# When the SyncE queue issues the later input transfers of a two-layer expert kernel

## The chip, the cores and the metric

The kernel runs on one core of a Trainium2 chip. The metric is device time in microseconds (us), the median of three runs. All inputs come from HBM over one DMA queue that the SyncE engine (SP) fills; the output goes back over the same queue.

## What is computed

Eight blocks of 128 tokens with 512 features each pass two layers of the same kind, and the result is added to the input. A layer multiplies by a 512x512 weight matrix and adds a low-rank part: eight experts of rank 16, of which two per token are chosen by router scores and weighed by a softmax over the two. The first layer adds a bias of 5 to the score of one expert per block; the second adds a bias vector to its output.

```
base = einsum('btd,od->bto', x, W)
logits = einsum('btd,ed->bte', x, Wr) + 5.0 * one_hot(language)
weights = softmax(top_k(logits, 2))
h = einsum('btd,erd->bter', x, A)
y = base + 2.0 * einsum('bter,bte,eor->bto', h, gates, B)
...
out = x + ffn(y)      # the same form with W_base, b_base, W_router, A, B of the second layer
```

Everything is float32.

## The kernel before

Because both layers are linear except for the gates, the kernel first multiplies the weights of the two layers together on the chip, and then sends the tokens once through the product. Every float32 operand is split into a high part (`_h`, a copy rounded to float32r, made mostly by ScalarE) and a low part (`_l`, the rest, made by VectorE with a subtraction, the helper `lo`, L325). Every product is three TensorE multiplications: high by high, high by low and low by high (`product`, L500 to L502, or L618, L621 and L622 in the first stage).

The order of the work is written out by hand, engine by engine, in five programs (`sync_program`, `gpsimd_program`, `scalar_program`, `vector_program`, `tensor_program`). They meet only through semaphores.

**Stage A** needs the tensor `s1`. It holds four row blocks (k from 0 to 3, `KC` of them), each 128 partitions by 1032 columns of float32: the first 392 columns (`RA`) are a part of the second layer's weights, the other 640 (`S1W`) are five blocks of first-layer weights. For each k TensorE runs five multiplications of high parts (L618), then ten with low parts (L621, L622); for the last k it is `product` at L625. Row block 0 comes in two transfers of 520 and 512 columns, row block 1 in two of 648 and 384 columns, row blocks 2 and 3 in one transfer each. That list is `S1_LOADS`; each transfer has its own semaphore `in_s1[n]`. `S1_CASTS` is the list of the seven pieces in which ScalarE makes the high parts (L251) and VectorE the low parts (L425).

**Stage B** multiplies the five blocks of `s1` by `m2b` (512 KB, split at L254 and L429), with `product` at L633. **The small sums** multiply the tokens `xt` by the small combined weights, for which `m1` (272 KB) and both halves of `xt` (1024 KB each) are needed; VectorE waits for both halves at L443 before its first sum at L444 and then makes the low parts of half 0 (two pieces, L445 and L446) and half 1 (L456, L462). After that VectorE works through sums, low parts and the gates of the first layer (L358 to L400) to the transposes of TensorE at L588. The rest is the large token products, the second layer's gates, and the output, which SP sends in nine transfers (L179).

**The SyncE program** issues in this order: the six transfers of `s1` (L166), `m2b` (L167), `m1` (L168), `ids` (4 KB, L169), the two halves of `xt` (L171), `b2` (256 KB, L172), `bias` (2 KB, L173), and then the outputs, each behind a wait for its result. Before the change it waits for nothing until the first output. No other engine issues a DMA.

TensorE begins with seven multiplications of a constant (L607), which need no input, and then waits for the first piece of `s1`.

Of the kernel before, what the change touches and what calls it, by code (L numbers as in the profile page):

```python
# [62 lines left out]
def adaln_ffn(nc: bass.Bass, s1_d, xt_d, m1_d, m2b_d, b2_d, bias_d, ids_d, out_d):  # L63
# [6 lines left out]
    with ExitStack() as ctx:  # L70
# [3 lines left out]
        def sem(name):  # L74
            return ctx.enter_context(nc.semaphore(name))
# [56 lines left out]
        in_s1 = [sem(f"in_s1_{n}") for n in range(len(S1_LOADS))]  # L132
# [30 lines left out]
        def sync_program(sp):  # L163

            for n, (k, a, b) in enumerate(S1_LOADS):
                sp.dma_start(s1[:, k, a:b], s1_d[k, :, a:b]).then_inc(in_s1[n], 16)  # L166
            sp.dma_start(m2b, m2b_d).then_inc(in_m2b, 16)  # L167
            sp.dma_start(m1[:], m1_d).then_inc(in_m1, 16)  # L168
            sp.dma_start(ids[:], ids_d).then_inc(in_ids, 16)  # L169
            for h in range(HALVES):  # L170
                sp.dma_start(xt[:, h], xt_d[h]).then_inc(in_x[h], 16)  # L171
            sp.dma_start(b2[:], b2_d).then_inc(in_b2, 16)  # L172
            sp.dma_start(bias[:], bias_d).then_inc(in_bias, 16)  # L173
            for n, (_, h, j, _, a, b) in enumerate(FINALS):
                if n < LAST_TWO:
                    sp.wait_ge(z_out, n + 1)
                else:
                    sp.wait_ge(z_out_a, n - LAST_TWO + 1)
                sp.dma_start(out_d[h, j, :, a:b], result[:, h, j, a:b]).then_inc(stored, 16)  # L179
            sp.wait_ge(stored, 16 * len(FINALS))  # L180
# [316 lines left out]
        def tensor_program(pe):  # L497
# [198 lines left out]
            for n in range(LAST_TWO, len(FINALS)):  # L696
                pe.wait_ge(p4_plus, n - LAST_TWO + 1)
                lora1(n)
                lora2(n)

        sync_program(nc.sync)
        gpsimd_program(nc.gpsimd)
        scalar_program(nc.scalar)
# [38 lines left out]
```

## Time and profile before

| | us |
|---|---|
| median of 3 runs (lowest, highest) | 73.29 (72.56, 73.4) |
| the profiled execution | 73.07 |
| its span in the profile | 71.8 |
| PE busy | 68.4 (95%) |
| weight loads (PEld) busy | 59.9 (83%) |
| VectorE (DVE) busy | 51.1 (71%) |
| ScalarE (ACT) busy | 32.8 (46%) |
| GpSimd (POOL) busy | 10.9 (15%) |

The span runs from the first recorded instruction to the last; the profiled execution's own time is 1.27 us longer, what lies around the span. The DMA engines are busy at the start, up to about 16 us, and again at the very end, for the output. The granted clock of TensorE is 1.00 in every stretch asked for.

### The profile page before, as it was taken

What the parts mean: (1) busy time and instruction counts of PE and PEld (TensorE: products, weight loads), DVE (VectorE), ACT (ScalarE), POOL (GpSimd) and SP (SyncE); (2) the same over time, 40 slices, a digit from 0 to 9 for tenths busy, and PEclk for the clock granted to TensorE, in tenths of its full rate; (3) what the DMA queues carried; (4) which work ended last, traced back from release to release, by engine and by line L of the source; (5) the groups of instructions that cost most, each with busy time, mean ns of one, the idle gap of its engine ahead of it and who ended that gap; (6) DMA issues with size and microseconds to landing.
All of it is one profiled execution on the core that took longest, in us unless ns stands there. A gap on an engine that the chain in (4) does not pass through costs nothing.

```text
span 71.8 us, 1111 instructions
## 1 busy us (share of the span) xinstructions
PE 68.4 (95%) x399; PEld 59.9 (83%) x399; DVE 51.1 (71%) x127; ACT 32.8 (46%) x59; POOL 10.9 (15%) x15
## 2 busy tenths in 40 slices
PE   5989999999999999999999999999999999999970
PEld 2259999999999999999888888877888787888960
DVE  0071689459999999999999882796887524069940
ACT  5165675389989994496534235030024080000050
POOL 4000000000000000000000009970000399400000
DMA  0899999980000000000000000000000000007877
GB/s 8 281 280 366 417 420 418 429 313 22 0 0 0 0 5 0 0 0 0 0 0 9 0 0 0 0 0 5 0 0 0 0 9 0 0 0 292 331 295 251
DMA packets 3173, 7.45 MB, mean 104 GB/s; under 512 B 608, under 2 KB 992, under 8 KB 2912
## 3 DMA queue, kind: packets, MB, share of 16 engines
q1 hardware_dynamic: 3168, 7.38, 27.5%
q8 instruction: 3, 0.05, 0.3%
q14 instruction: 2, 0.02, 0.1%
HBM read 5.28 MB, written 2.10 MB: 103 GB/s over the span
## 4 chain that ended last, share of the span: by engine, by line
PE 91%; DMA 4%; ACT 1%; issue 0%
PE ps L500 25%; PE ps L502 24%; PE ps L501 24%; PE ps L618 5%; DMA s<-in_s 4%; PE ps L621 4%; PE ps L622 4%; PE ps L588 2%; PE ps L598 2%; ACT s_h L251 1%; PE ps L600 1%; ACT xt L311 1%
## 5 line engine op out<-in xcount | busy, mean ns | idle before, releaser
L192 POOL TENSOR_TENSOR xt<-xt,s 128x512 f32<-128x512 f32 x8 | 10.0, 1288 | 50.4 <-DVE gated L400 50.4
L325 DVE TENSOR_TENSOR s_l<-s,s_h 128x1024 fp32r<-128x1024 f32 (+5 forms) x11 | 10.0, 936 | 2.8 <-ACT s_h L251 2.8
L247 ACT COPY s<-ps 128x512 f32<-128x512 f32 x8 | 4.7, 586 | 15.0 <-PE ps L502 15.0
L500 PE MATMUL ps<-cw,xt_h 128*128 128x272 f32 x32 | 9.3, 290 | 0.0
L501 PE MATMUL ps<-cw,xt_h 128*128 128x272 f32 x32 | 9.2, 288 | 0.0
L502 PE MATMUL ps<-cw,xt_l 128*128 128x272 f32 x32 | 9.2, 287 | 0.0
L415 DVE SCALAR_TENSOR_TENSOR xt<-ps,bias,xt 128x512 f32<-128x512 f32 x7 | 4.9, 748 | 3.4 <-PE ps L502 3.4
L251 ACT CAST s_h<-s 128x256 fp32r<-128x256 f32 (+4 forms) x7 | 4.5, 669 | 3.9 <-DMA s<-in_s 3.8
L501 PEld LDWEIGHTS ps<-cw,xt_h 128*128 128x128 f32 x32 | 6.0, 189 | 0.0
L502 PEld LDWEIGHTS ps<-cw,xt_l 128*128 128x128 f32 x32 | 6.0, 188 | 0.0
L500 PEld LDWEIGHTS ps<-cw,xt_h 128*128 128x128 f32 x32 | 6.0, 188 | 0.0
L501 PE MATMUL ps<-m2b_l,s_h 128*128 128x256 f32 x20 | 5.6, 281 | 0.0
L500 PE MATMUL ps<-m2b_h,s_h 128*128 128x256 f32 x20 | 5.6, 281 | 0.0
L502 PE MATMUL ps<-m2b_h,s_l 128*128 128x256 f32 x20 | 5.6, 279 | 0.0
L311 ACT ACTIVATE xt<-ps,bias 128x256 f32<-128x256 f32 x2 | 0.9, 474 | 10.0 <-PE ps L502 10.0
L224 ACT CAST s_h<-s 128x1024 fp32r<-128x1024 f32 x4 | 4.2, 1058 | 1.9 <-DVE s L331 1.9
L621 PE MATMUL ps<-s_l,s_h 128*128 128x392 f32 x15 | 5.1, 340 | 0.0
L622 PE MATMUL ps<-s_h,s_l 128*128 128x392 f32 x15 | 5.1, 340 | 0.0
L325 DVE TENSOR_TENSOR xt_l<-xt,xt_h 128x1024 fp32r<-128x1024 f32 x4 | 4.8, 1222 | 0.0
L502 PE MATMUL ps<-s_h,mt_l 128*128 128x512 f32 x12 | 4.7, 395 | 0.0
L500 PE MATMUL ps<-s_h,mt_h 128*128 128x512 f32 x12 | 4.7, 394 | 0.0
L501 PE MATMUL ps<-s_l,mt_h 128*128 128x512 f32 x12 | 4.7, 391 | 0.0
(121 smaller groups left out, 171.5 us busy)
## 6 DMA issues: line engine op xcount, KB each, us to landing
xt<-in_xt SPq DMA_DIRECT2D x2, 1024.0 KB, 9.6
out<-xt SPq DMA_DIRECT2D x7, 256.0 KB, 2.0
s<-in_s SPq DMA_DIRECT2D x2, 516.0 KB, 5.9
m2b<-in_m2b SPq DMA_DIRECT2D x1, 512.0 KB, 7.1
s<-in_s SPq DMA_DIRECT2D x1, 324.0 KB, 4.6
m<-in_m SPq DMA_DIRECT2D x1, 272.0 KB, 7.3
s<-in_s SPq DMA_DIRECT2D x1, 260.0 KB, 2.8
s<-in_s SPq DMA_DIRECT2D x1, 256.0 KB, 3.0
```

The source lines that it names most:

```text
L192: nc.gpsimd.tensor_tensor(result[:, h, j, :], result[:, h, j, :], terms[:, n, :], ALU.add).then_inc(x_plus, 1)
L224: nc.scalar.copy(xs_h[:, n - 1], xs[:, n - 1]).then_inc(s_hi, 1)
L247: nc.scalar.copy(terms[:, n, :], ps[:, bank, :]).then_inc(term_out, 1)
L251: nc.scalar.copy(s1_h[:, k, a:b], s1[:, k, a:b]).then_inc(s1_hi, 1)
L325: return nc.vector.tensor_tensor(out, whole, hi.bitcast(f32), ALU.subtract)
L415: nc.vector.scalar_tensor_tensor(result[:, h, j, a:b], ps[:, bank, a:b], bias[:, j:j + 1], result[:, h, j, a:b], ALU.add, ALU.add).then_in ...
L500: nc.tensor.matmul(out, lhs[0], rhs[0], start=start, stop=False, skip_group_check=again)
L501: nc.tensor.matmul(out, lhs[0], rhs[1], start=False, stop=False, skip_group_check=again)
L502: return nc.tensor.matmul(out, lhs[1], rhs[0], start=False, stop=stop, skip_group_check=again)
L618: nc.tensor.matmul(ps[:, d, 0:RA], weight(k, d)[0], m2a(k)[0], start=k == 0, stop=False)
L621: nc.tensor.matmul(ps[:, d, 0:RA], weight(k, d)[0], m2a(k)[1], start=False, stop=False)
L622: nc.tensor.matmul(ps[:, d, 0:RA], weight(k, d)[1], m2a(k)[0], start=False, stop=False)
```

## The change

Two waits are added to the SyncE program. The first stands before each of the issues of row blocks 2 and 3 and waits for the first transfer of `s1` (the first 520 columns of row block 0); it is written inside the loop and so runs for row block 2 alone. The second stands before `m2b`, and so before all that is issued after it, and waits for the third transfer of `s1` (the first 648 columns of row block 1). No transfer, size or order is changed.

```
             for n, (k, a, b) in enumerate(S1_LOADS):
+                if k == 2:
+                    sp.wait_ge(in_s1[0], 16)
                 sp.dma_start(s1[:, k, a:b], s1_d[k, :, a:b]).then_inc(in_s1[n], 16)
+
+            sp.wait_ge(in_s1[2], 16)
             sp.dma_start(m2b, m2b_d).then_inc(in_m2b, 16)
             sp.dma_start(m1[:], m1_d).then_inc(in_m1, 16)
             sp.dma_start(ids[:], ids_d).then_inc(in_ids, 16)
```

## Rows read from the trace of the kernel before

**Rows 1.** The page: busy time of engines, and the chain that ended last by engine.

```profile
PE 68.4 (95%) x399; PEld 59.9 (83%) x399; DVE 51.1 (71%) x127; ACT 32.8 (46%) x59; POOL 10.9 (15%) x15
...
PE 91%; DMA 4%; ACT 1%; issue 0%
```

**Rows 2.** Timeline of SP: start, duration, engine, line, operation, count.

```profile
0.74 2.75 SPq L166 DMA_DIRECT2D s<-in_s  x6
3.53 0.43 SPq L167 DMA_DIRECT2D m2b<-in_m2b  x1
5.16 1.45 SPq L171 DMA_DIRECT2D xt<-in_xt  x2
7.13 0.45 SPq L173 DMA_DIRECT2D bias<-in_bias  x1
```

**Rows 3.** Timeline of ACT: casts of `s1` and `m2b`; in brackets the idle time before, releaser.

```profile
3.59 1.32 ACT L251 CAST s_h<-s 128x392 fp32r<-128x392 f32 x3 [1.57 <-DMA s<-in_s]
6.27 1.15 ACT L251 CAST s_h<-s 128x648 fp32r<-128x648 f32 x2 [1.36 <-DMA s<-in_s]
8.11 1.06 ACT L251 CAST s_h<-s 128x1032 fp32r<-128x1032 f32 x1 [0.69 <-DMA s<-in_s]
9.39 1.06 ACT L251 CAST s_h<-s 128x1032 fp32r<-128x1032 f32 x1 [0.22 <-DMA s<-in_s]
10.65 1.14 ACT L254 CAST m2b_h<-m2b 128x512 fp32r<-128x512 f32 x2 [0.20 <-DMA m2b<-in_m2b]
13.74 0.49 ACT L215 CAST cw<-ps 128x392 fp32r<-128x392 f32 x1 [1.95 <-PE ps L502]
```

**Rows 4.** DMA issues: KB each, median us from issue to landing.

```profile
xt<-in_xt SPq DMA_DIRECT2D x2, 1024.0 KB, 9.6
s<-in_s SPq DMA_DIRECT2D x1, 516.0 KB, 5.5
m2b<-in_m2b SPq DMA_DIRECT2D x1, 512.0 KB, 7.1
s<-in_s SPq DMA_DIRECT2D x1, 260.0 KB, 2.8
s<-in_s SPq DMA_DIRECT2D x1, 256.0 KB, 3.0
```

**Rows 5.** Line L171 (xt): issue to landing.

```profile
DMA to landing us min/median/max: 8.7/9.6/10.4
```

**Rows 6.** Stretches: length, busy time by engine, clock, DMA share, GB/s.

```profile
0.00:1.60 1.60, 0.83 (x3) 0.30 (x4) 0.00 (x0) 0.87 (x1) 0.82 (x7) 1.00 0.00 0
1.60:1.80 0.20, 0.20 (x2) 0.13 (x1) 0.00 (x0) 0.20 (x1) 0.00 (x0) 1.00 0.75 83
1.80:3.60 1.80, 1.80 (x5) 0.44 (x3) 0.01 (x1) 0.23 (x2) 0.00 (x0) 1.00 0.89 278
3.60:5.40 1.80, 1.47 (x4) 1.04 (x4) 1.37 (x4) 1.22 (x3) 0.00 (x0) 1.00 0.93 280
5.40:7.20 1.80, 1.80 (x11) 1.80 (x11) 0.31 (x2) 0.93 (x2) 0.00 (x0) 1.00 0.98 368
7.20:9.00 1.80, 1.80 (x12) 1.80 (x11) 1.21 (x2) 1.11 (x2) 0.00 (x0) 1.00 1.03 418
```

**Rows 7.** DMA packets by size, stretch from 0 to 4.5 us.

```profile
DMA packets 368, 0.74 MB, mean 164 GB/s; under 512 B 32, under 2 KB 32, under 8 KB 368
```

**Rows 8.** Timeline of DVE, from the low parts of row blocks 2 and 3 on.

```profile
9.27 2.52 DVE L325 TENSOR_TENSOR s_l<-s,s_h 128x1032 fp32r<-128x1032 f32 x2 [0.86 <-ACT s_h L251]
11.70 1.29 DVE L325 TENSOR_TENSOR m2b_l<-m2b,m2b_h 128x512 fp32r<-128x512 f32 x2
18.27 1.22 DVE L328 TENSOR_TENSOR s<-xt 128x1024 f32<-128x1024 f32 x1
26.94 1.22 DVE L325 TENSOR_TENSOR xt_l<-xt,xt_h 128x1024 fp32r<-128x1024 f32 x1
41.44 1.29 DVE L400 TENSOR_TENSOR gated<-small,gate 128x512 f32<-128x512 f32 x2
```

**Rows 9.** Timeline of PE: the first and the second group of high-part multiplications.

```profile
4.25 1.74 PE L618 MATMUL ps<-s_h 128*128 128x392 f32 x5 [0.33 <-ACT s_h L251]
5.83 0.34 PE L621 MATMUL ps<-s_l,s_h 128*128 128x392 f32 x1
7.61 1.05 PE L618 MATMUL ps<-s_h 128*128 128x392 f32 x5
8.50 0.34 PE L621 MATMUL ps<-s_l,s_h 128*128 128x392 f32 x1
```

**Rows 10.** Timeline of PEld: weight loads that first need a late operand.

```profile
10.99 0.19 PEld L621 LDWEIGHTS ps<-s_l,s_h 128*128 128x128 f32 x1
12.77 0.19 PEld L500 LDWEIGHTS ps<-s_h 128*128 128x128 f32 x1
28.57 0.19 PEld L500 LDWEIGHTS ps<-cw,xt_h 128*128 128x128 f32 x1
42.88 0.14 PEld L588 LDWEIGHTS ps<-ident,gated 128*128 128x128 f32 x1
```

More of the change, by code:

```diff
@@ L165, in sync_program @@
             for n, (k, a, b) in enumerate(S1_LOADS):
+                if k == 2:
+                    sp.wait_ge(in_s1[0], 16)
                 sp.dma_start(s1[:, k, a:b], s1_d[k, :, a:b]).then_inc(in_s1[n], 16)
+            sp.wait_ge(in_s1[2], 16)
             sp.dma_start(m2b, m2b_d).then_inc(in_m2b, 16)
```

## The prediction, made before the result was known

> **What bounds the kernel now.** I read the page first. TensorE is busy for 68.4 us of 71.8, and the chain that ended last is PE for 91%, DMA for 4% and ACT for 1% [rows 1]. The 4% is one piece, 0.04 x 71.8 = 2.9 us: the first transfer, issued at 0.74 and landed just before ACT's first cast at 3.59 [rows 2, 3]. So DMA sets the end only until 3.6 us; from 4.25 on TensorE carries it. Next I read TensorE's own start. Its first five multiplications run from 4.25 to the next group at 5.83, 1.58 us; the same five for row block 1 take 7.61 to 8.50, 0.89 us [rows 9]. From 5.40 on PE is busy in whole stretches [rows 6]. The one place in which an earlier input could help is therefore 1.58 - 0.89 = 0.69 us wide. Everything else that the change can do is a loss: it can only make TensorE wait where it now does not.
>
> **What the change does to the issues.** The six issues of s1 take 2.75 us [rows 2], so about 0.46 us each, at 0.74, 1.20, 1.67, 2.13, 2.60 and 3.06. The first four don't move. Block 2 now waits for the landing at 3.59: it moves from 2.60 to about 3.6, block 3 from 3.06 to 4.1. The second wait ends with the third transfer, at 6.27 [rows 3]. m2b moves from 3.53 to 6.3, by 2.75 us, and behind it on the same queue m1, ids, both halves of xt, b2 and bias move by as much; the last of them, bias, from 7.13 [rows 2] to 9.9. Nothing else stands on SP behind these waits until the first output, dozens of us later, and no other engine issues DMAs. A wait itself costs its engine nothing here but the time until it is released.
>
> **Does the stream of bytes notice?** The first bytes flow between 1.60 and 1.80 [rows 6], about 1.0 us after the first issue at 0.74. I take 1.05 us from an issue to the point where its bytes can flow. When does the stream need them? Transfers 1 to 4 hold 260 + 256 + 324 + 192 = 1032 KB, or 1057 kB. By 3.60 us 0.2 x 83 + 1.8 x 278 = 517 kB have flowed, by 5.40 us 1021, by 7.20 us 1683, by 9.00 us 2436 [rows 6].
> - Block 2 is needed at 1057 kB: (1057 - 1021) / 368 = 0.1, so at 5.5. It is ready at 3.6 + 1.05 = 4.65. Margin 0.85 us.
> - Block 3 is needed at 1585 kB, at 6.9; ready at 4.1 + 1.05 = 5.15.
> - m2b is needed at 2114 kB: 7.2 + 431 / 418 = 8.2; ready at 6.3 + 1.05 = 7.35. Margin 0.85 us, the smallest with that of block 2.
> - m1 (at 2638 kB, 9.5) is ready at 6.8 + 1.05 = 7.85; the halves of xt, issued at 7.9 and 8.6, are ready at 9.0 and 9.7, needed from 10.1 and 12.7.
>
> So the stream never runs dry, and each landing stays where it is: cost 0. This rests on transfers being served one after the other, so that a later issue neither slows an earlier transfer nor lands later itself. One row bears on that. The fourth transfer is the only early one with rows under 2 KB (384 columns, 1536 B); it is issued at 2.13, yet by 4.5 us no packet between 512 B and 2 KB has moved: the counts under 512 B and under 2 KB are both 32 [rows 7]. It waited at least 2.4 us where the first waited 1.0. Bytes of a later transfer do not push in ahead.
>
> **What a late landing would cost**, to price the other cases. Block 2's low part is ready at 9.27 + 2.52 / 2 = 10.53 and TensorE wants it at 10.99: slack 0.46. Block 3's is ready at 11.79, wanted at 12.77: slack 1.0. m2b's low part ends at 12.99, before ACT can go on at 13.74: slack 0.75. xt lands at 5.16 + 8.7 to 5.9 + 10.4, at about 16.3 for the later half [rows 5]; VectorE reaches it at 18.27: slack 1.9. VectorE's own chain has slack too: the low part of the last token piece is ready at 28.16 and wanted at 28.57 (0.4 us), the first gated block at 41.44 + 0.65 = 42.1 and wanted at 42.88 (0.8 us) [rows 3, 8, 10]. These are the covers under which the forecast of nothing lies; if they go, the price is the excess over them.
>
> **The sum.** Gain at the start: between 0 and 0.69 us. Transfer 2 lands at 1.20 + 3.0 = 4.2 [rows 4], before the casts that it feeds, which run without a break behind it from 3.59 (1.32 us for three, [rows 3]), and the added waits hold back only issues from 2.60 on. The third reading of the gap is TensorE itself: all five have the granted clock 1.00 in the page's measure [rows 6], yet they take 1.74 us together against 1.05 later [rows 9], so part of the 0.69 is slow multiplications, not missing input. I take 0. Loss: between 0 and 1.1 (below); I take 0, being nearest to the row on the 1.0 us start. 73.07 + 0 = 73.07 for the profiled execution; the median of the runs shown is 0.22 above it, so I put **73.2 us**.
>
> **A rule against this change.** The issue row [rows 4] shows 2.8 us from issue to landing for the first transfer, of which 260 KB at about 280 GB/s is 0.95, so some 1.9 us are not bytes. The Trainium skill, DMA: Bandwidth & Descriptors, section Rules for kernel authors, says to issue a DMA early and wait for it late, so that its fixed set-up cost overlaps. By that rule holding transfers back exposes this cost, and the sum would be that of the first rival below; by the rows of the stream it is still overlapped by the bytes ahead.
>
> **Rival 1, slower: every landing moves as its issue does.** Mechanism: the time from issue to landing (5.5 for block 2, 7.1 for m2b, [rows 4]) stays, because it is latency and not queueing. Place: blocks 2 and 3 land 1.0 later, m2b and what follows 2.75 later. Block 2: 1.0 - 0.46 = 0.55 us stall of TensorE at 11. m2b would land at 13.4; its two casts and low parts end at 15.3 or so, ACT goes on at 15.3 instead of 13.74, and VectorE's chain is 1.57 late. At 28.6 that is 1.57 - 0.4 = 1.15 us of stall in all (the 0.55 is in it); at 42.9 it is 0.8, already covered. Time 73.07 + 1.1 = 74.2, 1.5% slower. It decides once a landing is later than its slack above. Against it: 5.5 and 7.1 us for similar sizes, beside 2.8 for the first, are queueing by their growth. Half of it (only m2b's part, or only block 2's) gives 73.5 to 73.7. Chance of this family 10%. Over 74.5, the 2% bound, it would need a further mishap: 2%.
>
> **Rival 2, faster: the first four transfers are freed of company.** DMA moves only 278 and 280 GB/s up to 5.4 us and 418 later [rows 6]. If issues of blocks 2, 3 and m2b between 2.6 and 3.9 are what holds it down, transfers 2 to 4 land some 0.3 us sooner. Bound: the 0.69 us of the gap, 73.07 - 0.69 = 72.4; likelier 0.2, 72.9, since only transfer 2 feeds that gap. For it: the low rate with a DMA share near 0.9. Against it: shorter rows explain the rate as well, and the order of packets [rows 7]. Chance 15%, nearly all within 2%.
>
> **Rival 3: it does nothing because nothing is held.** If the first landing came before 2.60, the first wait would be empty. It comes at 3.59, so this is excluded in the trace; the waits do hold SP, the forecast is that no one notices.
>
> **How the numbers follow.** Forecast of no effect (73.0 to 73.4 with the spread of runs) 73%, rival 2 15%, rival 1 family 10% plus 2% beyond. A change of under 2% (1.47 us) counts as none, about what a measurement of this kernel can tell. Nothing in rival 2 reaches 2%: 2% chance left for a gain from something unseen. Slower by over 2%: 3%. Same: 95%. The range takes the runs' own spread (72.56 to 73.4), rival 2's likely value and rival 1's half: **72.5 to 73.9**.
>
> **What the changed profile should show.** SP's issues of s1 in two parts, four from 0.74, two from 3.6, then m2b at 6.3 and bias near 9.9. ACT's casts still at 8.1, 9.4 and 10.65 within 0.2, the DMA rate between 5.4 and 16 us without a hole, TensorE's first weight load of low parts of block 2 still at 11.0. Issue to landing shrinks to about 4.4 for block 2 and m2b, and 6.9 for xt. The prediction is wrong if a stretch after 4.6 us has a DMA share well below 1, if TensorE idles after 5.8, or if the casts of 8.11 and 10.65 move by more than 0.5.

## The result, and the profile after

The changed kernel is slower by half a per cent: 73.53 us median (72.64 to 73.87, 22 runs) against 72.88 (72.56 to 73.4, 22 runs), a ratio of 1.0051 with a 95% interval of 1.0028 to 1.0074, so 0.2 to 0.55 us. The medians lie 0.65 us apart, because the ratio leaves out every run more than 1.5% above the fastest of its kernel, three of the changed kernel's 22. Twelve of these 22 runs are slower than the slowest of the kernel before. Two later measurements of the same kernel gave 1.0023 (0.9985 to 1.0062) and 1.0045 (1.0011 to 1.0079).

The forecast was 73.2 in a range of 72.5 to 73.9. The time lies in the range; the forecast of no effect does not hold. The 73.2 started from a median of three runs, 73.29, where 22 runs give 72.88, so it lies nearer to the measured 73.53 than the forecast change of 0 deserves.

The profiled execution of the changed kernel is, by chance, the fastest of its 22 (72.64 us). It shows the moved issues, but the loss has to be looked for in another one. The page's first lines, whose busy times answer to [rows 1], and its DMA rates in slices of 1.78 us:

```profile
span 71.3 us, 1111 instructions
...
PE 68.0 (95%) x399; PEld 59.4 (83%) x399; DVE 51.1 (72%) x127; ACT 32.8 (46%) x59; POOL 10.9 (15%) x15
...
GB/s 6 300 258 330 386 385 401 423 395 88 0 0 0 0 5 0 0 0 0 0 0 9 0 0 0 0 0 5 0 0 0 0 9 0 0 0 301 330 294 252
```

The SyncE timeline of the same execution, where [rows 2] had m2b at 3.53, xt at 5.16 and bias at 7.13:

```profile
3.43 0.81 SPq L168 DMA_DIRECT2D s<-in_s  x2
5.92 0.33 SPq L171 DMA_DIRECT2D m2b<-in_m2b  x1
7.24 1.09 SPq L175 DMA_DIRECT2D xt<-in_xt  x2
8.86 0.50 SPq L177 DMA_DIRECT2D bias<-in_bias  x1
```

The first row is blocks 2 and 3: the wait runs ahead of block 2 alone and ends at 3.43 with the first landing, and block 3 follows on the queue; SP waited 0.9 us there and 1.7 us ahead of m2b. ScalarE's casts, whose idle time before ends with a landing, answer to [rows 3]:

```profile
5.93 1.15 ACT L255 CAST s_h<-s 128x648 fp32r<-128x648 f32 x2 [1.08 <-DMA s<-in_s]
8.17 1.06 ACT L255 CAST s_h<-s 128x1032 fp32r<-128x1032 f32 x1 [1.10 <-DMA s<-in_s]
9.46 1.06 ACT L255 CAST s_h<-s 128x1032 fp32r<-128x1032 f32 x1 [0.23 <-DMA s<-in_s]
10.72 1.15 ACT L258 CAST m2b_h<-m2b 128x512 fp32r<-128x512 f32 x2 [0.20 <-DMA m2b<-in_m2b]
```

Row block 1's first part landed at 5.93 here, 6.27 in before; block 2 landed at 8.17, 8.11 in before. So all landings ahead of block 2 were early in this execution, and block 2 was not: it came 2.24 us behind block 1's first part instead of 1.84. TensorE's weight loads show how little was left. The first row is VectorE's, the other two are loads:

```profile
9.33 2.52 DVE L329 TENSOR_TENSOR s_l<-s,s_h 128x1032 fp32r<-128x1032 f32 x2 [1.26 <-ACT s_h L255]
9.69 0.90 PEld L622 LDWEIGHTS ps<-s_h 128*128 128x128 f32 x5
10.62 0.19 PEld L625 LDWEIGHTS ps<-s_l,s_h 128*128 128x128 f32 x1
```

The low parts of block 2 were ready at 9.33 + 2.52 / 2 = 10.59, and the first load that needs them stands at 10.62 (10.99 in [rows 10]): the 0.46 us of slack is spent.

One landing behind the second wait was late even here: the later half of xt, issued at 7.90, landed 9.3 us later at 17.2, where before it was 16.4. VectorE's 1.9 us of slack covered it.

### The profile page after: what moved, and what is told of

It reads as the page before. It is cut to its first block, busy times and chain, and to the rows that moved or that the text cites. A ratio compares the mean times of both kernels' runs of the same rounds, so it can differ in the third digit from the quotient of the medians.

```text
span 71.3 us, 1111 instructions
## 1 busy us (share of the span) xinstructions
PE 68.0 (95%) x399; PEld 59.4 (83%) x399; DVE 51.1 (72%) x127; ACT 32.8 (46%) x59; POOL 10.9 (15%) x15
## 4 chain that ended last, share of the span: by engine, by line
PE 90%; DMA 4%; ACT 1%; SPq 1%; issue 0%
PE ps L504 25%; PE ps L506 24%; PE ps L505 24%; DMA s<-in_s 4%; PE ps L622 4%; PE ps L626 4%; PE ps L625 4%; PE ps L592 2%; PE ps L602 2%; PE ps L604 1%; ACT xt L315 1%; ACT s_h L255 1%; SPq L168 1%
```

## Where the loss is: another execution of the changed kernel

A third measurement of the changed kernel (h3_both_waits_third, ratio 1.0045) left a profile that shows the loss, 73.73 us (its twelve runs have a median of 73.48). Its ScalarE timeline:

```profile
5.63 1.15 ACT L255 CAST s_h<-s 128x648 fp32r<-128x648 f32 x2 [0.68 <-DMA s<-in_s]
9.27 1.05 ACT L255 CAST s_h<-s 128x1032 fp32r<-128x1032 f32 x1 [2.49 <-DMA s<-in_s]
10.53 1.06 ACT L255 CAST s_h<-s 128x1032 fp32r<-128x1032 f32 x1 [0.22 <-DMA s<-in_s]
11.78 1.14 ACT L258 CAST m2b_h<-m2b 128x512 fp32r<-128x512 f32 x2 [0.18 <-DMA m2b<-in_m2b]
```

Block 1's first part is even earlier, at 5.63, but block 2 lands at 9.27, 3.64 us behind it, and blocks 3 and m2b follow 1.1 us later than in before. TensorE's weight loads of the same execution pay for it:

```profile
10.37 0.84 PEld L622 LDWEIGHTS ps<-s_h 128*128 128x128 f32 x5 [0.57 <-ACT s_h L255]
11.71 0.19 PEld L625 LDWEIGHTS ps<-s_l,s_h 128*128 128x128 f32 x1 [0.50 <-DVE s_l L329]
...
13.42 0.19 PEld L504 LDWEIGHTS ps<-s_h 128*128 128x128 f32 x1
```

It waits 0.57 us for the cast of block 2 and 0.50 us for its low part. In before neither waits. The five loads stand there at

```profile
10.11 0.90 PEld L618 LDWEIGHTS ps<-s_h 128*128 128x128 f32 x5
```

and the other two at 10.99 and 12.77 [rows 10], the last of them 0.65 us earlier than here. The whole execution took 73.73 - 73.07 = 0.66 us longer than the profiled one of before, so all that TensorE is late by at the start of block 3 reaches the end. The two waits make 1.07; about 0.4 is made good, 0.32 by an earlier end of row block 1 (the shorter start, below) and the rest by closer multiplications behind the waits. The stream of bytes in the same execution, with the columns of [rows 6]:

```profile
3.60:5.40 1.80, 1.42 (x6) 0.88 (x6) 1.34 (x4) 1.23 (x3) 0.00 (x0) 1.00 0.93 318
5.40:7.20 1.80, 1.80 (x12) 1.80 (x11) 0.99 (x2) 1.15 (x2) 0.00 (x0) 1.00 0.98 303
7.20:9.00 1.80, 1.80 (x12) 1.80 (x11) 0.57 (x2) 0.00 (x0) 0.00 (x0) 1.00 0.85 254
```

Before it was 280, 368 and 418 GB/s. While block 2 flows, the rate falls to 303 and 254 instead of rising, with the DMA engines marked busy for 0.98 and 0.85. The stream has no complete hole. What is late is a part of it: a transfer's semaphore rises by 16 in steps of one, and of block 2's steps in h3's trace twelve came by 7.34 us, one at 8.16 and the last three at 9.16 to 9.24. In before fourteen came by 7.59 and the last two at 8.08. The wait ends with the last step. Packets of 4128 bytes, which are those of blocks 2 and 3, take 0.16 us as a rule; eight of those that started between 6.1 and 7.8 us in h3 took 0.7 to 1.24 us, and none between 5 and 9 us in before took 0.7.

## The experiments

Ratios are against runs of the kernel before on the same chip, with 95% intervals.

**One wait at a time.** e1 keeps the first, e2 the second.

```
 e1:  for ...: if k == 2: sp.wait_ge(in_s1[0], 16)
-     sp.wait_ge(in_s1[2], 16)
 e2:
-     if k == 2: sp.wait_ge(in_s1[0], 16)
      sp.wait_ge(in_s1[2], 16)
```

> Only the wait before row blocks 2 and 3. The changed kernel is 0.5% slower (about +0.37 us). Theory A (row block 2 lands later, and its slack of 0.46 us ahead of TensorE's first weight load of its low parts is used up): all of the loss is here, +0.3 to +0.45 us against before, and this profile shows row block 2 landing 1.5 us or more after the second part of row block 1 where it was 1.27 us. Theory B (m2b and the tokens behind it come late and push VectorE's chain past its slack of 0.4 us at 28.6 us): 0 +- 0.1 us here. Theory C (the waits cost nothing, only the speed of the whole input stream differs): 0 +- 0.1 us here.

> Only the wait before m2b and all later inputs. Theory A: 0 +- 0.1 us against before. Theory B: +0.3 to +0.45 us, with VectorE's first sum of the tokens later than in before and a gap on TensorE near 23 or 28.6 us. Theory C: 0 +- 0.1 us.

e1: 1.0001 (0.9968 to 1.0033). e2: 1.001 (0.997 to 1.0049). Neither shows the loss. In e1's profile block 2 landed at 8.02, in e2's at 8.12. Taken alone this speaks against Theory A, so e1 was measured again:

> Only the first wait, again. Theory A: the whole loss of the changed kernel is here. Theory D: less than with both waits, because m2b's landing keeps its place and only block 2's slack is spent: 0 to +0.2 us. If it is 0 again and both waits together are at +0.3 or more, the two waits don't add up and the second one is needed for the loss.

f2: 1.0048 (1.0012 to 1.0083), 73.46 against 72.92 us, about as much as both waits together. Its profile has block 2 landing at 9.20 and TensorE waiting 0.6 us for its cast and 0.5 us for its low part. The same kernel thus gave 0.0 and 0.5%, and the two profiles differ in block 2's landing, 8.02 and 9.20. Theory D's 0 to 0.2 us was too low, Theory A's whole loss fits: the first wait alone can carry the loss, and it does so in a part of the executions.

The second wait alone, in e2, does move a landing. Block 2 was on time at 8.12, but m2b, issued at 6.08 instead of 3.53, came 0.7 us later than in [rows 3], and ScalarE waited for it:

```profile
11.35 1.14 ACT L256 CAST m2b_h<-m2b 128x512 fp32r<-128x512 f32 x2 [0.92 <-DMA m2b<-in_m2b]
```

In e4, below, with block 2 at 8.44, m2b came 1.2 us later, at 11.83. In e1 the late one is block 3, cast at 10.02 instead of 9.39. A late landing after a hold is thus not special to block 2; special to block 2 is that its slack is the smallest.

**More of the first wait.** It waits for the second transfer instead of the first.

```
-                    sp.wait_ge(in_s1[0], 16)
+                    sp.wait_ge(in_s1[1], 16)
```

> Both waits, but the first one waits for the second transfer, which landed 0.6 us after the first (4.18 against 3.57 us in before). Theory A: row block 2 lands another 0.5 to 0.6 us later and every bit of it reaches the end: +0.8 to +1.0 us against before, and a gap of 0.3 us or more on TensorE between the high and the low products of row block 2. Theory B: as the changed kernel, +0.37 us, since m2b's issue does not move. Theory C: 0 +- 0.1 us, or as the changed kernel.

The median is 74.33 us against 73.19 us, 1.1 us more, with 10 of 12 runs at 73.98 or above. The ratio, 1.0016, rests on three of the 12 and so leaves out the effect itself; the median is the number to read. Blocks 2 and 3 are issued at 4.16, and the profile (74.19 us) has block 2 at 9.74 in ScalarE's timeline:

```profile
9.74 1.05 ACT L255 CAST s_h<-s 128x1032 fp32r<-128x1032 f32 x1 [2.80 <-DMA s<-in_s]
```

and in that of the weight loads:

```profile
10.84 0.83 PEld L622 LDWEIGHTS ps<-s_h 128*128 128x128 f32 x5 [1.10 <-ACT s_h L255]
12.18 0.19 PEld L625 LDWEIGHTS ps<-s_l,s_h 128*128 128x128 f32 x1 [0.51 <-DVE s_l L329]
```

The issue is 0.7 us later than in the changed kernel. Its landing is 0.1 to 0.5 us later than the late ones there (9.20 to 9.60), and the loss by medians grows from 0.65 to 1.1 us. Theory A expected 0.8 to 1.0 us, B and C at most 0.37; 1.1 fits A alone.

**Block 2 not held.** Both waits stay, the first one a step later.

```
-                if k == 2:
+                if k == 3:
```

> Both waits, but row block 2 is issued at once and only row block 3 is held for the first landing. Theory A: row block 2 lands as before and row block 3 has 1.0 us of slack, so 0 to +0.1 us against before. Theory B: as the changed kernel, +0.37 us.

e4: 0.9973 (0.9944 to 1.0003), 72.95 against 73.19 us; block 2 landed at 8.44. The loss is gone although m2b and all behind it are held as in the changed kernel. A second measurement (k2, below) gave 1.0029 (0.9986 to 1.0072). Both intervals contain 1 and their mean is 1.000.

**The changed kernel and the kernel before, once more.**

> The changed kernel again, beside the other three on one chip. Theory A (held blocks land late and TensorE waits for block 2's parts) and theory D (several chains meet TensorE with almost no slack, above all ScalarE's copy of the fourth small sum at 31.6 us, so that a late m2b or a late block 2 both reach the end): +0.2 to +0.5 us against before. Theory C (no effect of the waits, the first measurement was the scatter of runs): within 0.1 us. A profile of a typical run should show either a wait of TensorE for block 2's casts near 10.6 us (A, D) or one at the seventh small sum (D alone).

> The kernel before itself, as a control: 0 within the interval by every theory. Its profile gives a second sample of all landings: if block 2 lands 1.2 to 1.3 us after the second part of row block 1 and the later half of xt near 16.4 us again, the later landings in the kernels with waits (17.0 to 17.6) come from the waits; if they scatter by 0.5 us or more, they need not.

f1: 1.0023 (0.9985 to 1.0062); its profile (73.75 us) has block 2 at 9.28 and TensorE waiting for it as in h3. f4: 1.0024 (0.9989 to 1.006), which is how far the kernel before differs from itself, and as much as f1: these two beside each other show no loss; its profile (73.07 us) has block 2 at 8.01 and the later half of xt at the same time as in before to within 0.1 us. So one measurement of 12 runs can't tell 0.3% apart, and the landings are the better witness than the medians.

**More of the second wait.** No first wait, and m2b waits for block 2.

```
-                if k == 2:
-                    sp.wait_ge(in_s1[0], 16)
-            sp.wait_ge(in_s1[2], 16)
+            sp.wait_ge(in_s1[4], 16)
```

> No first wait; m2b and what follows wait for the landing of row block 2 (8.1 us in before) instead of the first part of row block 1 (6.3). m2b can then flow at about 9.1 where the stream wants it at 8.2, so it and all behind it land about 1 to 1.5 us late, m2b near 12. Theory A: 0, since the row blocks are untouched. Theory D: VectorE's low parts of m2b end near 14.3 us, ScalarE's first cast of the products starts that much later, and ScalarE's copy of the fourth small sum comes 0.4 to 0.9 us later than TensorE wants it: +0.4 to +0.9 us, with a wait of TensorE for L232's line near 31.6 us.

f3: 1.0127 (1.0079 to 1.0175) of six runs. Here the stream did run dry. The stretches of the profile around m2b's issue, which stands at 8.04 on SP:

```profile
7.20:8.00 0.80, 0.80 (x4) 0.80 (x4) 0.62 (x2) 0.00 (x0) 0.00 (x0) 1.00 0.80 325
8.00:9.00 1.00, 1.00 (x6) 1.00 (x5) 0.00 (x0) 0.95 (x1) 0.00 (x0) 1.00 0.17 70
9.00:10.80 1.80, 1.80 (x12) 1.80 (x12) 1.58 (x2) 1.16 (x2) 0.00 (x0) 1.00 0.94 308
10.80:12.60 1.80, 1.80 (x12) 1.80 (x11) 0.97 (x2) 0.81 (x2) 0.00 (x0) 1.00 1.17 227
```

From 8.04 to 9.0 only the rest of block 3 flows, and m2b's first packet starts at 9.00, 1.0 us after the issue. This confirms the first-byte time that the prediction took from the start of the kernel; but after it the rate is 308 and 227 GB/s where before had over 400. m2b landed at 11.79, 3.7 us after its issue. The Trainium skill, DMA: Bandwidth & Descriptors, section Latency and other measured facts, puts the first byte of such a DMA at about 600 ns. The row has 1.0 us from the issue, and this one decides.

The expectation named ScalarE's copy of the fourth small sum as the place where a late m2b reaches the end. In before this copy ends at 31.20 + 0.38 and the weight load behind it stands at 31.62, so there is almost no slack. To test it the copy was moved ahead of the cast that waits for VectorE:

```
             take_small(2)
+            take_small(3)
             hi_s(3)
             hi_t(4)
-            take_small(3)
```

> As f3_second_wait_block2 (m2b and all behind it wait for row block 2's landing; 0.8 us slower than before), with ScalarE's copy of the fourth small sum moved ahead of the cast of the third token sum, which waits for VectorE. Theory D (the late m2b reaches the end through that copy, which TensorE awaits at the seventh small sum): the loss falls to +0.3 to +0.5 us, bounded by the next slacks of VectorE's chain (0.4 us at the fifth small sum, 0.8 at the transposes). If the loss goes another way, for example through a late start of the casts of the products themselves, it stays at +0.7 to +0.9.

> The kernel before with the same copy moved. In its profile TensorE loses only 0.04 us there, so 0 to -0.15 us; the gain can only come in runs whose start is early. If it is slower, the copy's place mattered for VectorE's chain.

> The changed kernel with the same copy moved. Theory A+ (the loss is TensorE waiting near 10 us for a block 2 that lands at 9.2 instead of 8.1 in part of the runs): the copy is no part of it, +0.2 to +0.4 us against before, as the changed kernel. Theory D with m2b's path as the main one: the loss falls to 0 +- 0.1.

g1 is f3 with the copy moved, g2 the kernel before and g3 the changed kernel. g1: 1.0082 (1.0011 to 1.0153), six runs. g2: 1.002 (0.9968 to 1.0072). g3: 1.009 (1.0028 to 1.0151). g1 and f3 overlap too widely to tell whether the copy was f3's path; that is left open. The profiles of f3 (74.65 us) and g1 (75.13 us) can't show it either, as both began with a long stretch of slow multiplications (last section). g3 is plain: the copy is no remedy for the changed kernel's loss. Its profile (74.08 us) has block 2 at 9.60, and TensorE waits 1.0 us for the cast and 0.5 us for the low part.

**Taking away TensorE's need for block 2.** In h1 (both waits) and h2 (none) the casts of blocks 2 and 3 read block 1.

```
-                act.wait_ge(in_s1[n], 16)
-                nc.scalar.copy(s1_h[:, k, a:b], s1[:, k, a:b]).then_inc(s1_hi, 1)
+                act.wait_ge(in_s1[min(n, 3)], 16)
+                nc.scalar.copy(s1_h[:, k, a:b], s1[:, min(k, 1), a:b]).then_inc(s1_hi, 1)
...                                              # VectorE's low parts in the same way
```

Both kernels leave out the use of blocks 2 and 3, which are still transferred; VectorE waits for them only ahead of its first token sum.

> Both waits, but the casts of row blocks 2 and 3 read row block 1's columns and no longer wait for blocks 2 and 3 to land; these two are still transferred, in the same order, and left unused, so part of the result is computed from the wrong rows. TensorE then depends on blocks 2 and 3 no more. Theory A+ (the loss of the changed kernel is the late landing of block 2, 3 behind it): the same time as h2_before_free within 0.1 us. Theory D (m2b and the tokens behind it carry the loss): 0.3 us or more above h2_before_free.

> The kernel before with the same substitution, as the partner of h1_both_waits_free: casts of blocks 2 and 3 from block 1's columns. Both theories: equal to before or up to 0.15 us below it, since TensorE hardly waits for block 2 there.

> The changed kernel once more, on the chip of the two above, so that the loss to be explained is measured beside them: +0.2 to +0.6 us against before. Its profile is a further sample of block 2's landing: near 8.1 us, or at 9.2 or later.

h1: 1.0036 (1.0 to 1.0071). h2: 1.0023 (0.9988 to 1.0058). Their medians are both 73.30 us; h3 beside them is 73.48. The difference between h1 and h2 is 0.1%, within the 0.1 us expected by A+, but the intervals alone would also allow most of h3's 0.45%. h1's profile says more than its median. Block 2 landed at 9.24 and m2b at 11.77, as late as in h3, and the execution still took only 73.15 us. What a late m2b and xt do once block 2 is out of the way is in its weight loads:

```profile
31.73 0.19 PEld L506 LDWEIGHTS ps<-cw,xt_h 128*128 128x128 f32 x1 [0.34 <-ACT small L236]
```

TensorE arrived early and waited 0.34 us for the copy of the fourth small sum. This load stands 0.11 us later than in before (31.62). So VectorE's and ScalarE's chain, held by the second wait, costs about 0.1 us against before in this execution; the 0.66 of h3 is block 2's.

**Was there a gain that a better hold keeps?** TensorE's first five multiplications were shorter in the held profiles. In the changed kernel's:

```profile
4.10 1.48 PE L622 MATMUL ps<-s_h 128*128 128x392 f32 x5 [0.18 <-ACT s_h L255]
5.42 0.34 PE L625 MATMUL ps<-s_l,s_h 128*128 128x392 f32 x1
```

From the first row to the second is 1.32 us, 1.58 in [rows 9]; the row of five itself is 1.48 us long, 1.74 in [rows 9] and 1.38 in h3. An eighth multiplication of the constant, to close the gap ahead of them, was tried on the kernel before (`WARMUPS = 8`):

> The kernel before with eight instead of seven multiplications of the constant at the start. The eighth fills TensorE's 0.33 us gap before its first real multiplication at 4.25. If the doubled duration of the first two to four real multiplications (667 against 340 ns), and the rare runs of 74.5 us and more, come from that gap, the median falls by up to 0.3 us and those runs vanish; if not, 0 or +0.1 us (the eighth ends up to 0.1 us after the first piece is ready).

g4: 1.0008 (0.9963 to 1.0052); its row of five is 2.02 us long. No gain. Then three kernels that don't hold block 2: k2 is e4 again, k1 is e4 with the early copy, k3 is k1 without the second wait.

> Row block 2 issued at once, row block 3 held for the first landing, m2b and later held as in the changed kernel, and ScalarE's copy of the fourth small sum moved ahead of the cast that waits for VectorE. In e4_hold_block3_only the start of TensorE was 0.45 us shorter than in before (first group of low products at 5.4 against 5.8) and 0.21 us was given back at that copy. If both hold, -0.2 to -0.4 us against before; if the early start is chance, 0 +- 0.15.

> e4_hold_block3_only again (it had 0.27% less than before, with an interval that touches 0). If the hold of block 3 helps the start and block 2 is not held, -0.1 to -0.3 us; if not, 0 +- 0.15.

> Only row block 3 held, for the first landing, with the copy moved and no wait ahead of m2b. m2b then lands as in before. If the short start comes from SP issuing nothing between 3.1 and 3.5 us, -0.2 to -0.4 us; if it needs the second wait, 0 +- 0.15.

k1: 1.0021 (0.9978 to 1.0064). k2: 1.0029 (0.9986 to 1.0072). k3: 1.0016 (0.9976 to 1.0056). The row of five is 1.63, 2.15 and 1.54 us long, and 1.38 in e4. Over all twenty profiles it is

| held for a landing | profiles | length of the five, us |
|---|---|---|
| blocks 2 and 3 | after, e1, f1, f2, g3, h1, h3, e3 | 1.38 to 1.52 |
| neither | before, f4, e2, f3, g1, g2, g4, h2 | 1.60 to 2.37 |
| block 3 alone | e4, k1, k2, k3 | 1.38 to 2.15 |

So the shorter start is hardly chance where block 2 is held: the eight such profiles all lie below the eight in which nothing is held ahead of m2b. It is the multiplications themselves that are shorter: the first two took 0.42 and 0.45 us in the changed kernel's profile and 0.67 and 0.64 in before. Where only block 3 is held, it comes in some executions. Why fewer issues before 3.4 us go with faster multiplications is open. The gain is some 0.3 us or more at the start and need not reach the end: h1 lost 0.34 us of it at the copy, and where block 2 came late it was used up there. It is one reason why e1, whose block 2 was on time, did not lose. None of the variants measurably beats the kernel before.

**All profiles together.** Block 2's landing (ScalarE's cast or, in h1 and h2, the DMA's landing) against whether it was held:

| block 2 | profiles | landing, us |
|---|---|---|
| issued at once | before, f4, e2, f3, g1, g2, g4, h2, e4, k1, k2, k3 | 7.96 to 8.80, eleven of twelve under 8.6 |
| held for the first landing | after, e1 | 8.17, 8.02 |
| the same | f1, f2, g3, h1, h3 | 9.28, 9.20, 9.60, 9.24, 9.27 |
| held for the second landing | e3 | 9.74 |

And for the kernels in which block 2 is needed and held, time of the profiled execution by landing: 8.02 gave 73.00, 8.17 gave 72.64, 9.20 gave 73.67, 9.27 gave 73.73, 9.28 gave 73.75, 9.60 gave 74.08, 9.74 gave 74.19 us. From 9.20 on each 0.1 us of landing is 0.1 us of time. The 8.80 of the unheld ones is g4, whose last step alone came 1.0 us behind the other fifteen: a late part of block 2 occurs without a hold too, in one of twelve profiles against five of seven.

## Why the prediction was wrong

**What bounds the kernel**: right. TensorE carries the end, and the profiled times follow its waits and its slow multiplications in the first 14 us.

**What the change does to the issues**: right in direction and nearly in size. SP waited twice; blocks 2 and 3 went out at 3.43 instead of 3.6, m2b at 5.92 instead of 6.3, bias at 8.86 instead of 9.9, as the issues behind a wait took 0.33 to 0.5 us and the landings were early.

**Does the stream of bytes notice**: this is the step that failed. It took a transfer as ready 1.05 us after its issue, compared that with the time at which the stream's total reaches it, found a margin of 0.85 us and costed the landing at 0. The 1.05 us for the first byte holds (f3). Two things were wrong. First, a transfer that is ready in time by this count can still land late: in 5 of 7 profiles with block 2 held for the first landing, it landed at 9.2 or later, 0.4 us beyond the latest of the twelve unheld ones. m2b, whose margin was the same 0.85 us, came 0.7 us late in e2 and 1.2 in e4 with block 2 on time, at no visible cost. Second, the margin was computed for the sum of all bytes, while a landing is that of its last part; the sum in h3 never shows a hole, only a lower rate. Why a part of block 2 is late by about 1 us when block 2 is issued some 2 us before the stream's total reaches it, and not when it is issued 2.9 us before, and why not in every execution, is not settled by these runs. The long packets show where the time went, not why. That part of the earlier argument which the packets bore out, that later transfers don't push ahead of earlier ones, was not enough to exclude a loss.

**What a late landing would cost**: block 2's slack of 0.46 us was the right term, and it decided. For m2b the slack of 0.75 held in h3 (ScalarE went on at 14.39 after TensorE, not after m2b). One slack was missing from the list: the copy of the fourth small sum, with 0.04 us in before. It took back 0.34 us in h1, but did not make the loss.

**The gain at the start**: a second term, put at 0, that was not 0. The prediction saw that part of the 0.69 us was slow multiplications, but gave the change no power over them. With block 2 held the five took 1.38 to 1.52 us against 1.74. Together with the stream's failed 0 this makes an error of two signs: about 0.3 us gained at the start, about 1.1 us of waits where block 2 is late. That the result lies only 0.3 us from 73.2 is in part luck.

**Rival 1** had the mechanism for block 2: a landing that moves with its issue, 1.0 us later, which measured 1.1 to 1.5 in five of seven profiles, with a stall after 0.46 us of slack. It gave 73.5 to 73.7 for this half alone, and the measured median is 73.53; that fits the mechanism, though it had neither the executions that escape nor the gain at the start. Its other half, m2b 2.75 us late, did not occur; m2b came 1.1 us late in h3 and was on time in the changed kernel's own profile. I gave the whole family 10%, on the ground that 5.5 and 7.1 us from issue to landing were queueing. Most of it was: with block 2 on time, m2b's issue moved by 2.4 to 3.1 us (after, e2, e4) and its landing by 0.1 to 1.2. But the queueing had also covered a risk of a late part that no row of before shows, since nowhere in it does a transfer flow soon after its issue except the very first.

**The rule of the Trainium skill** to issue a DMA early and wait for it late (DMA: Bandwidth & Descriptors, Rules for kernel authors) was set aside in favour of the sum over rows. The runs agree with its advice: block 2 issued 0.84 us later cost 0.37 us by the ratio and 0.65 by the medians, 1.6 us later 1.1 us.

**Rival 2** did not occur by its mechanism. Block 1's first part landed at 5.93 and 5.63 against 6.27, but f4, which holds nothing, had it early as well (its cast of block 1 began by 5.9), and TensorE did not wait for it in either. Its bound, the gap at the start, was the right place: the gap shrank, by faster multiplications and not by earlier landings.

**What the profile should show**: of the signs named there as the refutation, f1, f2, g3 and h3 show the idle TensorE after 5.8 and the cast of 8.11 moved by more than 0.5; the changed kernel's own profile is one of the executions that escaped.

## What to carry to other kernels

Hold a transfer back only if what it feeds has slack for a landing that moves as the issue does, even where the queue ahead of it seems full: here 0.84 us of hold cost up to 1.5 us of landing against 0.46 us of slack. A margin from the sum of bytes says nothing of a transfer's last part, and a landing is that part's; keep more than that margin, and look for a row in which a transfer flows soon after its issue; where there is none, its price is unknown and belongs in the forecast, not only in the range. When an effect comes in some executions only, one profile of the changed kernel may be one that escaped: compare several.

## What had not been expected of the hardware

TensorE's first real multiplications run slow, down to half speed, for a time that differs between executions, at a granted clock of 1.00 in every stretch. Counting those that took over 0.45 us, it is none to two of them in the eight profiles with blocks 2 and 3 held, none to six in nine others, and 12 to 17 in three (f3, g1, k2), and those three executions took 74.65 to 75.33 us. In k2's (75.33 us) the multiplications of 392 columns stood 0.33 us apart and took 0.53, 392 columns in 0.33 us being 1.2 GHz, and by 10.7 us they took 0.34 as everywhere else:

```profile
6.89 0.53 PE L625 MATMUL ps<-s_l,s_h 128*128 128x392 f32 x1
7.21 0.53 PE L626 MATMUL ps<-s_h,s_l 128*128 128x392 f32 x1
...
10.86 0.34 PE L626 MATMUL ps<-s_h,s_l 128*128 128x392 f32 x1
11.04 0.34 PE L625 MATMUL ps<-s_l,s_h 128*128 128x392 f32 x1
```

The kernel before has runs of such times too (74.57 to 75.29 us, four of 29 in the last measurement), and the changed kernel as well (74.6 and 74.95 us in f1), so these long ones are not an effect of the change alone; what starts or ends them is open.
